# Three instead of two last expert blocks scattered by one-hot products in a four-layer graph network

## The chip, the cores and the metric

The kernel runs on one NeuronCore of one Trainium2 chip. The metric is the time of one execution on the device in microseconds; lower is better.

## The reference

A graph network of 625 nodes with 256 features and 20000 edges has four layers. Each layer adds a graph convolution of the normalised features to them, and then a feed-forward part with experts, again of the normalised features. In layers l0, l1 and l3 each node goes to two of eight experts, picked by a router:

```python
x = x + gnn(layernorm(x), edges)
x = x + ffn(layernorm(x))

# ffn of l0 and l1; l3 has silu(x w1) * (x w3) in place of gelu
top_w, top_i = top_k(x @ Wg + bg, 2)         # per node
w_dense = sum(one_hot(top_i, 8) * softmax(top_w))
for e in range(8):
    h = gelu(x @ W1[e] + b1[e])              # 256 -> 1024 (l3: 682)
    out += w_dense[:, e] * (h @ W2[e] + b2[e])
```

In l2 the router picks the same two experts for all nodes, and that layer has no part in the change. All data are float32.

## The kernel before

The nodes lie in T = 5 tiles of R = 125 rows. The engines run separate programs, tied by semaphores that are written out by hand; nothing reorders the instructions of an engine.

The expert part of l0, l1 and l3 is called a stage here (`sparse_experts`; q is 0, 1, 2). The 1250 pairs of a node and an expert are sorted by expert into slots, each expert's share padded to blocks of 128 slots; 17 blocks (`TOKEN_BLOCKS`) hold any outcome. All engines then go over the blocks through `token_blocks`: blocks 0 to 2 are written out, a hardware loop of `LOOPED` rounds does two blocks a round, and the last blocks are written out again. In one block

- SyncE (`load_blocks`) loads the expert's two weight matrices into WA and WB, and the 128 input rows into XR;
- TensorE (`block_of_tokens`, L944) multiplies the rows with the first matrix, in 4 jobs (l3: 6); ScalarE applies Gelu (in l3 Silu, and VectorE multiplies by the gate); L902 (`turn_rows`) transposes the rows of the next block; L965 multiplies with the second matrix into the bank YB;
- VectorE copies YB to YO (L1796), and SyncE stores YO to the DRAM tensor `slot_results`, two blocks later in its own program.

Blocks 0 to 2 get their rows not by DMA but by products with one-hot matrices PM, which VectorE writes (`permutation`, L1721). The blocks from `LATE` on are not stored. For them PM is written a second time (in block 1), `late_slots` (L911, in block 2) multiplies it with weights and node numbers, and `late_weights` makes of that the weight of each slot. When such a block is done, VectorE writes the one-hot matrix SS (`late_rows`, L1751), weighs YB and splits it into two parts YH and YL (`weighted`, L1730 and L1732), and TensorE adds SS times both parts to the five tiles OUT in PSUM (`scatter`, L922: 5 tiles times 2 parts). `scatter` of a late block stands between the first and the second product of the block after it; that of the last block stands at the end.

The results in DRAM come back by ten indirect DMAs (two slots for each of five tiles), which GpSimd issues when all stores of the stage have landed (`move_rows`, L563). VectorE adds them to the features X with their weights (L1803, ten of them), after its part of the last block, then adds OUT (L1808, five), and then the next layer's normalisation begins. TensorE does work of the next layer that needs no features, then warm-up products whose results nobody reads (`keep_warm`, L667), and then waits for the normalised features with a transpose (`turn`, L652); the first product behind that is the wide one of L659.

Of the kernel before, what the change touches and what calls it, by code (L numbers as in the profile page):

```python
# [23 lines left out]
R, T = 125, 5  # L24
# [24 lines left out]

SLOTS = 128  # L50
TOKEN_BLOCKS = (2 * N - EXPERTS) // SLOTS + EXPERTS
LOOPED = (TOKEN_BLOCKS - 5) // 2
TURNED_FROM = 3
LATE = TOKEN_BLOCKS - 2
GATHERS = LATE + 1
TURNED = [(TOKEN_BLOCKS - TURNED_FROM) // 2, (TOKEN_BLOCKS - TURNED_FROM + 1) // 2]
STORED = [(LATE + 1) // 2, LATE // 2]
INFO = 2 * EXPERTS + 2
# [42 lines left out]
def graph_network(nc, a, out):  # L101
    with ExitStack() as ctx:
# [65 lines left out]
        rden = sb("rden", [R, T, 8])  # L168
        ON = SG[0:R, 1, SLOTS:SLOTS + D]
        AB = SG[:, :, :].rearrange("p a n -> p (a n)")[:, 384:384 + KC * R].rearrange("p (c n) -> p c n", n=R)  # L170
        ADX = sb("ADX", [P, KC, P + 8])
        WAX = sb("WAX", [P, KC, P])
        EDR = sb("EDR", [R, T, 8])
        EDN = sb("EDN", [R, T, 8])
        ST = sb("ST", [R, T, 6])
# [22 lines left out]
        WT = HT[0:EXPERTS, 7, :].rearrange("p (t r) -> p t r", r=R)  # L198

        ZH, ZL = sb("ZH", [R, T, D], F32R), sb("ZL", [R, T, D], F32R)  # L200
        PM = sb("PM", [R, T, 2 * SLOTS], F32R)

        BL = 18
        slot_work = [KT[0:R, 1, k * BL * 2 * T:(k + 1) * BL * 2 * T].rearrange("p (b t) -> p b t", b=BL) for k in range(2)]
# [23 lines left out]
        EOB = sb("EOB", [P, BL])  # L228
        EOU = sb("EOU", [P, BL], U32)
        EOH = sb("EOH", [P, BL, EXPERTS])  # L230
        TI = sb("TI", [P, 2, INFO])
        TW8 = sb("TW8", [P, 2, 2 * EXPERTS])
        WSL = sb("WSL", [P, 3])
        deg = sb("deg", [R, T])
        dinv = sb("dinv", [R, T])
# [20 lines left out]

        HB = [PS[:, 0, :], PS[:, 1, :]]
        GB = PS[:, 2, :].rearrange("p (f n) -> p f n", f=KC)
        IB = PS[:, 4, 0:2 * INFO].rearrange("p (b n) -> p b n", b=2)
        YB = PS[:, 3, :]  # L260
        OUT = [PS[:, 5 + t // 2, (t % 2) * D:(t % 2 + 1) * D] for t in range(T)]

# [165 lines left out]
        @block.sync  # L428
        def _(sp):
            sp.dma_start(src_i, a["src"]).then_inc(in_edges, 16)  # L430
            sp.dma_start(dst_i, a["dst"]).then_inc(in_edges, 16)
            sp.dma_start(X[:, :, :], a["x"]).then_inc(in_x, 16)
            sp.wait_ge(rows_zero, 1)
            sp.dma_start(XS.rearrange("(b p) d -> p b d", p=SLOTS),
                         zero_rows.unsqueeze(1).broadcast_to([P, TOKEN_BLOCKS, D])).then_inc(rows_cleared, 16)

            def load_blocks(name, w1, w2):

                q, jobs, jbase = STAGE[name], JOBS[name], JBASE[name]
                sp.wait_ge(blocks_known, q + 1)  # L440

                def load(b, c, i):
                    e = sp.value_load(EOU[0:1, bass.ds(b, 1)], min_val=0, max_val=EXPERTS - 1)
                    if c >= 2:

                        sp.wait_ge(hidden, jobs * b + (jbase - jobs))
                    if c >= TURNED_FROM:
                        sp.wait_ge(rows_sent, 16 * 2 * T * (q + 1))
                        sp.dma_start(XR[:, c % 2, :], XS[bass.ds(b * SLOTS, SLOTS), :]).then_inc(in_XR[c % 2], 16)
                    sp.dma_start(WA[c % 2][:, 0:W1_COLS[name]], w1[e]).then_inc(in_WA[c % 2], 16)  # L450
                    if c >= 2:

                        sp.wait_ge(yb_ready, b + (TOKEN_BLOCKS * q - 1))
                    if name == "l3":
                        sp.dma_start(WB[c % 2][:, 0:5 * D], w2[e, :, 0:5 * D]).then_inc(in_WB[c % 2], 16)
                        sp.dma_start(WB[c % 2][0:HID3[5], 5 * D:6 * D], w2[e, 0:HID3[5], 5 * D:6 * D])\
                          .then_inc(in_WB[c % 2], 16)
                    else:
                        sp.dma_start(WB[c % 2][:, 0:8 * D], w2[e]).then_inc(in_WB[c % 2], 16)
                    if c >= 2:  # L460

                        sp.wait_ge(y_copied, b + (LATE * q - 1))
                        sp.dma_start(YS[bass.ds(b * SLOTS - 2 * SLOTS, SLOTS), :], YO[:, c % 2, :])\
                          .then_inc(y_stored[c % 2], 16)

                token_blocks(sp, load)

            load_blocks("l0", a["l0_w1"], a["l0_w2"])
            load_blocks("l1", a["l1_w1"], a["l1_w2"])

            sp.wait_ge(picked, 1)
            for k in range(2):
                e = sp.value_load(I8[0:1, 0, k:k + 1], min_val=0, max_val=EXPERTS - 1)
                sp.dma_start(WA[k][:, 0:1024], a["l2_w1"][e]).then_inc(in_WA[k], 16)
                sp.dma_start(WB[k][:, 0:1024], a["l2_w2"][e]).then_inc(in_WB[k], 16)
                sp.dma_start(B1S[:, k, :], a["l2_b1"][e]).then_inc(in_sel[k], 16)
            load_blocks("l3", a["l3_w13"], a["l3_w2"])
            sp.wait_ge(x_ready, 1)
            sp.dma_start(out, X[:, :, :]).then_inc(out_sent, 16)
            sp.wait_ge(out_sent, 16)  # L480
# [164 lines left out]
        def _(pe):  # L645
# [212 lines left out]
            def sparse_experts(name):  # L858
# [47 lines left out]
                def late_slots():  # L906

                    pe.wait_ge(perm_ready, 3 * q + 3)
                    for k in range(2):
                        for t in range(T):  # L910
                            last = pe.matmul(IB[:, k, :], PM[:, t, k * SLOTS:(k + 1) * SLOTS], WDT[:, t, :],  # L911
                                             start=(t == 0), stop=(t == T - 1))
                    last.then_inc(info_ready, 1)

                def scatter(b):

                    done = 2 * q + b - LATE + 1
                    pe.wait_ge(info_done, done)
                    pe.wait_ge(y_parts, done)
                    for t in range(T):  # L920
                        for part in (YH, YL):
                            last = pe.matmul(OUT[t][0:R, :], SS[:, t * R:(t + 1) * R], part[:, :],  # L922
                                             start=False, stop=False, skip_group_check=True)
                    last.then_inc(scattered, 1)

                def block_of_tokens(b, c, i):
# [8 lines left out]
                    for j in range(jobs):  # L935
# [9 lines left out]
                                                 WA[s][:, f * n1 + at:f * n1 + at + w], XB[:, s, f, :],  # L945
                                                 start=(f == 0), stop=(f == KC - 1))
                        last.then_inc(hid_ready, 1)
                    if last_block:
                        scatter(b - 1)
                    if c == 0:  # L950
                        gather(1, [0, 1])
# [7 lines left out]
                    for m, w in enumerate(hid):  # L959
                        if name == "l3" or m % 2 == 0:  # L960
                            job = m if name == "l3" else m // 2
                            pe.wait_ge(hidden, jobs * b + (jbase + job + 1))
                        if c >= 1 and m == 0 and not last_block:
                            pe.wait_ge(y_copied, b + LATE * q)
                        last = pe.matmul(YB[:, 0:D], HT[0:w, m, 0:SLOTS], WB[s][0:w, m * D:(m + 1) * D],  # L965
                                         start=(m == 0), stop=(m == len(hid) - 1))
# [378 lines left out]
        def _(dve):  # L1345
# [366 lines left out]
            def sparse_experts(name, source):  # L1712
# [13 lines left out]
                def weighted(b, col):  # L1726

                    dve.wait_ge(yb_ready, b + (TOKEN_BLOCKS * q + 1))
                    own.wait()
                    own.step(v.tensor_scalar(YH[:, :], YB[:, 0:D], WSL[:, col:col + 1], None, ALU.mult))  # L1730
                    own.wait()
                    v.scalar_tensor_tensor(YL[:, :], YB[:, 0:D], WSL[:, col:col + 1], YH[:, :].bitcast(F32),  # L1732
                                           ALU.mult, ALU.subtract).then_inc(y_parts, 1)
                    dve.wait_ge(y_parts, 2 * q + col + 1)

                def late_weights():

                    dve.wait_ge(info_ready, q + 1)
                    own.step(v.tensor_copy(TI[:, :, :], IB[:, :, :]))
                    own.wait()  # L1740
                    own.step(v.tensor_tensor(
                        TW8[:, :, :].rearrange("p b (h e) -> p b h e", h=2),
                        TI[:, :, 0:2 * EXPERTS].rearrange("p b (h e) -> p b h e", h=2),
                        EOH[:, LATE:LATE + 2, :].unsqueeze(2).broadcast_to([P, 2, 2, EXPERTS]), ALU.mult))
                    own.wait()
                    own.step(v.tensor_reduce(WSL[:, 0:2], TW8[:, :, :], AX.X, ALU.add))
                    own.wait()

                def late_rows(k):
# [4 lines left out]
                def block_of_tokens(b, c, i):  # L1754
# [3 lines left out]
                    if c < 2:  # L1758

                        dve.wait_ge(gathered, GATHERS * q + c + 1)  # L1760
                        permutation(LATE if c else 1, 0)
                        permutation(LATE + 1 if c else 2, 1).then_inc(perm_ready, 1)
                    if name == "l3":
                        for j in range(jobs):
                            w = HID3[j]
# [4 lines left out]
                        late_weights()  # L1770
                    if late:
                        if b > LATE:
                            dve.wait_ge(scattered, 2 * q + 1)
                        late_rows(b - LATE)
                    if name == "l0" and isinstance(b, int):

                        t = b if b < 3 else b - TOKEN_BLOCKS + T
                        dve.wait_ge(lnc_ln, T + t + 1)
# [24 lines left out]
                        own.step(v.scalar_tensor_tensor(X[:, t, :], VS[:, t, k * D:(k + 1) * D], TWM[:, t, k:k + 1],  # L1803
                                                        X[:, t, :], ALU.mult, ALU.add))
                own.wait()
                dve.wait_ge(scattered, 2 * (q + 1))
                for t in range(T):
                    own.step(v.tensor_tensor(X[:, t, :], X[:, t, :], OUT[t][0:R, :], ALU.add))  # L1808
                own.wait()
# [273 lines left out]
```

## Time and profile before

| | |
|---|---|
| time, median of 3 runs | 1208.86 us (1208.28 to 1209.62) |
| the profiled execution's own time | 1208.7 us |
| its span, first to last instruction | 1206.5 us |
| mean granted TensorE clock, share of full speed | 0.919 |
| busy: TensorE products, VectorE, ScalarE, GpSimd | 1078.2, 574.1, 413.3, 221.9 us |

The span lies 2.2 us below the time of the same execution; what lies around it belongs to the start and the end. Busy times of different engines overlap, so they don't add up to the span. A granted clock of 1.0 is 2.4 GHz, 0.5 is 1.2 GHz; a value between them is a mean over a stretch.

### The profile page before, as it was taken

To read this page: it belongs to the slowest core of one execution; us is meant where nothing else is said; L and a number is where in the kernel's file an instruction comes from. 1 tells how busy PE (TensorE), PEld (TensorE's weight loads), DVE (VectorE), ACT (ScalarE), POOL (GpSimd) and SP (SyncE) were. 2 spreads that over 40 slices of the span, in tenths; PEclk is the share of its full clock that TensorE was granted. 3 is DMA by queue.
4 is the path that set the end of the run, shared out by engine and by line. 5 is a ranking of instruction groups with operands and counts; after the bars stand their busy time and mean duration, and the time that the engine had idled before them with its cause. 6 is when DMAs were issued, how large, how long until landed. Compare 5 with 4: busy or idle time off the path is not lost.

```text
span 1206.5 us, 20994 instructions
## 1 busy us (share of the span) xinstructions
PE 1078.2 (89%) x7516; PEld 922.7 (76%) x7516; DVE 574.1 (48%) x1778; ACT 413.3 (34%) x985; POOL 221.9 (18%) x202
## 2 busy tenths in 40 slices
PE   9999898989989999877889999767768998999995
PEld 9999476675789899856789999555557778888884
DVE  8998562643654200558652001466764346322223
ACT  1001463544633333248324444165631110222220
POOL 2000030000015200435130002255531010300004
PEclk9999899999998999977879999866659998999998
DMA  6000010000019899300058997100002000877772
GB/s 190 1 1 1 1 36 1 35 0 18 1 36 324 304 329 320 113 0 2 1 195 299 319 317 244 27 1 1 1 1 70 1 1 11 282 264 249 262 272 78
DMA packets 40999, 139.04 MB, mean 115 GB/s; under 512 B 9482, under 2 KB 24074, under 8 KB 29924
## 3 DMA queue, kind: packets, MB, share of 16 engines
q1 hardware_dynamic: 31744, 124.28, 29.3%
q0 software_dynamic: 9184, 13.83, 4.0%
q8 instruction: 43, 0.70, 0.2%
q14 instruction: 28, 0.22, 0.1%
HBM read 125.42 MB, written 12.61 MB: 114 GB/s over the span
## 4 chain that ended last, share of the span: by engine, by line
PE 72%; DVE 14%; issue 4%; POOL 3%; ACT 3%; DMA 2%; POOLq 0%; DVEq 0%; SPq 0%; ACTq 0%
PE PS L944 16%; PE PS L965 12%; PE PS L718 8%; PE PS L682 6%; PE PS L732 6%; PE PS L659 5%; PE PS L667 5%; PE PS L708 3%; POOL VS L563 3%; PE PS L800 2%; DVE WA L1470 2%; PE PS L892 1%; PE PS L854 1%; DMA slot_results<-row_space 1%; PE PS L652 1%
## 5 line engine op out<-in xcount | busy, mean ns | idle before, releaser
L944 PE MATMUL PS<-XB,WA 128*128 128x128 f32 (+1 forms) x1904 | 236.8, 283 | 3.3 <-ACT XB L1235 1.3
L944 PEld LDWEIGHTS PS<-XB,WA 128*128 128x128 f32 (+1 forms) x1904 | 227.9, 190 | 14.8 <-issue 8.0
L965 PE MATMUL PS<-WB,HT 128*128 128x256 f32 x748 | 173.6, 382 | 1.9 <-DVE row_space L1796 1.9
L965 PEld LDWEIGHTS PS<-WB,HT 128*128 128x128 f32 x748 | 136.7, 190 | 23.7 <-issue 7.9
L718 PE MATMUL PS<-ident,WB 125*125 125x125 f32 x600 | 117.4, 337 | 41.8 <-DVE WA L1470 28.4
L718 PEld LDWEIGHTS PS<-ident,WB 125*125 125x125 f32 x600 | 94.5, 231 | 66.1 <-issue 60.5
L1250 ACT ACTIVATE HT<-PS,WA 128x128 f32<-128x128 f32 x272 | 85.0, 364 | 147.0 <-PE PS L944 147.0
L1796 DVE COPY row_space<-PS 128x256 f32<-128x256 f32 x45 | 19.1, 424 | 229.2 <-PE PS L965 229.0
L667 PE MATMUL PS<-ident 128*128 128x128 f32 x880 | 114.5, 294 | 5.0 <-POOL ident L490 2.2
L667 PEld LDWEIGHTS PS<-ident 128*128 128x128 f32 x880 | 112.0, 210 | 6.1 <-POOL ident L490 2.2
L1160 ACT ACTIVATE WB<-WB,nmx 125x625 f32<-125x625 f32 x120 | 97.5, 812 | 54.7 <-PE PS L718 30.6
L682 PE MATMUL PS<-HT 125*125 125x313 f16 x800 | 109.3, 297 | 3.3 <-DVE HT L1394 2.8
L682 PEld LDWEIGHTS PS<-HT 125*125 125x125 f16 x800 | 106.7, 136 | 5.9 <-DVE HT L1394 3.4
L563 POOL DMA_INDIRECT VS<-slot_results,POSL x30 | 37.0, 1235 | 351.8 <-DMA slot_results<-row_space 343.5
L584 POOL TENSOR_TENSOR KT<-LNC,HT 125x625 f32<-125x625 f32 x60 | 83.9, 1400 | 91.3 <-DVE mx L1459 43.7
L732 PE MATMUL PS<-WA,VS 125*64 125x125 f32 (+1 forms) x1200 | 79.7, 333 | 4.0 <-ACT WA L1169 3.1
L1459 DVE CUSTOM_DVE_ANT_0 WB<-PS,LNC 125x625 f32<-125x625 f32 x60 | 48.6, 809 | 58.8 <-PE PS L708 55.2
L1169 ACT ACTIVATE WA<-PS 125x625 f32<-125x625 f32 x80 | 55.2, 690 | 59.5 <-PE PS L718 59.3
L732 PEld LDWEIGHTS PS<-WA,VS 125*64 125x64 f32 (+1 forms) x1200 | 64.0, 154 | 12.7 <-ACT WA L1169 4.0
L1245 ACT ACTIVATE SG<-PS 128x128 f32<-128x128 f32 x102 | 28.2, 277 | 115.8 <-PE PS L944 115.8
L1767 DVE TENSOR_TENSOR HT<-PS,SG 128x128 f32<-128x128 f32 x102 | 29.5, 290 | 70.4 <-ACT SG L1245 70.4
L1393 DVE TENSOR_SCALAR HT<-iota_n,row_space 125x626 f16<-125x626 f16 x160 | 59.9, 374 | 0.7 <-PE PS L682 0.5
(330 smaller groups left out, 1251.1 us busy)
## 6 DMA issues: line engine op xcount, KB each, us to landing
WB<-in_l_w SPq DMA_DIRECT2D x34, 1024.0 KB
WA<-in_l_w SPq DMA_DIRECT2D x17, 1364.0 KB, 6.0
WA<-in_l_w SPq DMA_DIRECT2D x17, 1030.0 KB, 5.1
WA<-in_l_w SPq DMA_DIRECT2D x17, 1028.0 KB, 6.2
WB<-in_l_w SPq DMA_DIRECT2D x17, 640.0 KB
slot_results<-row_space SPq DMA_DIRECT2D x45, 128.0 KB, 5.5
row_space<-slot_rows SPq DMA_DIRECT2D x42, 128.0 KB, 2.1
slot_rows<-KT SPq DMA_DIRECT2D x1, 2176.0 KB, 21.6
```

Source lines behind the costliest of these rows:

```text
L563: pool.indirect_dma_start(VS[:, t, k * D:(k + 1) * D], None, YS, bass.IndirectOffsetOnAxis(ap=POSL[:, t, k:k + 1], axis=0))\
L584: nc.gpsimd.tensor_tensor(SC[k % 2], lnc[:, t, 0:N], HT[0:R, (4 if name == "l1" else 0) + h, :], ALU.add).then_inc(source_terms, 1)
L659: last = pe.matmul(slot[0:rows_out, lo:lo + w], lhs[c], rhs[c][:, lo:lo + w], start=(c == 0), stop=(c == len(lhs) - 1))
L667: pe.matmul(bank, ident[:, :], ident[:, :], start=True, stop=True)
L682: last = pe.matmul(PS[0:R, bank, 0:HALF], OHD[:, n % RING, t * R:(t + 1) * R], OHS[:, n % RING, 0:HALF], start=(b == 0), stop=(b == GROUP ...
L718: last = pe.transpose(G5[0:R, s, 0:R], PR[:, k % 2, s * R:(s + 1) * R], ident[0:R, 0:R])
L732: last = pe.matmul(YT[t % 2][j * dh:(j + 1) * dh, c, :], VS[:, s, h * dh:(h + 1) * dh], turned_probs(g * per + j, per)[:, s, :], start=(s ...
L944: last = pe.matmul(HB[j % 2][0:w, k * SLOTS:(k + 1) * SLOTS], WA[s][:, f * n1 + at:f * n1 + at + w], XB[:, s, f, :], start=(f == 0), stop= ...
L965: last = pe.matmul(YB[:, 0:D], HT[0:w, m, 0:SLOTS], WB[s][0:w, m * D:(m + 1) * D], start=(m == 0), stop=(m == len(hid) - 1))
L1160: act.activation(PR[:, k % 2, :], SM[:, k % 2, :], ACT.Exp, bias=nmx[:, k % 2:k % 2 + 1], accum_out=den[:, t, h:h + 1]).then_inc(prob, 1)
L1250: last = act.activation(HT[:, m, 0:SLOTS], HB[j % 2][:, k * SLOTS:(k + 1) * SLOTS], ACT.Gelu, bias=WA[s][:, 2048 + m:2049 + m])
L1393: v.tensor_scalar(OHD[:, n % RING, :], iota_n[0:R, 0:N + 1], dst_f[:, n:n + 1], None, ALU.is_equal)
```

## The change

`LATE` goes from 15 to 14, so that blocks 14, 15 and 16 instead of 15 and 16 are scattered by products, and blocks 0 to 13 instead of 0 to 14 are stored. The loop has five rounds instead of six, and blocks 13 to 16 instead of 15 and 16 are written out behind it. PM, TI, TW8 and the bank IB grow to three blocks. Room for that comes from ADX and WAX, two buffers of the next layer's attention weights, which move into columns of HT that the experts leave unused. SyncE's program leaves out the store in block 16. VectorE writes one permutation more in block 1. `scatter` now stands in blocks 15 and 16. A preparation of the next layer (LNC2) stays with the blocks that had it.

```diff
-LOOPED = (TOKEN_BLOCKS - 5) // 2
+LOOPED = (TOKEN_BLOCKS - 7) // 2
 TURNED_FROM = 3
-LATE = TOKEN_BLOCKS - 2
-GATHERS = LATE + 1
+LATES = 3
+LATE = TOKEN_BLOCKS - LATES
+GATHERS = TOKEN_BLOCKS - 1
...
-        ADX = sb("ADX", [P, KC, P + 8])
-        WAX = sb("WAX", [P, KC, P])
+        ADX = HT[:, 0, SLOTS:SLOTS + KC * (P + 8)].rearrange("p (c n) -> p c n", c=KC)
+        WAX = HT[:, 1, SLOTS:SLOTS + KC * P].rearrange("p (c n) -> p c n", c=KC)
...
-        PM = sb("PM", [R, T, 2 * SLOTS], F32R)
+        PM = sb("PM", [R, T, LATES * SLOTS], F32R)
...
-        IB = PS[:, 4, 0:2 * INFO].rearrange("p (b n) -> p b n", b=2)
+        IB = PS[:, 4, 0:LATES * INFO].rearrange("p (b n) -> p b n", b=LATES)
...
-                    if c >= 2:
+                    if c >= 2 and not (isinstance(b, int) and b - 2 >= LATE):
                         sp.wait_ge(y_copied, b + (LATE * q - 1))
                         sp.dma_start(YS[bass.ds(b * SLOTS - 2 * SLOTS, SLOTS), :], YO[:, c % 2, :])\
...
                     pe.wait_ge(perm_ready, 3 * q + 3)
-                    for k in range(2):
+                    for k in range(LATES):
                         for t in range(T):
                             last = pe.matmul(IB[:, k, :], PM[:, t, k * SLOTS:(k + 1) * SLOTS], WDT[:, t, :],
...
-                    done = 2 * q + b - LATE + 1
+                    done = LATES * q + b - LATE + 1
...
-                    if last_block:
+                    after_late = isinstance(b, int) and b > LATE
+                    if after_late:
                         scatter(b - 1)
...
-                        if c >= 1 and m == 0 and not last_block:
+                        if c >= 1 and m == 0 and not after_late:
                             pe.wait_ge(y_copied, b + LATE * q)
...
                         permutation(LATE if c else 1, 0)
-                        permutation(LATE + 1 if c else 2, 1).then_inc(perm_ready, 1)
+                        if c == 1:
+                            permutation(LATE + 1, 1)
+                        permutation(LATE + 2 if c else 2, 2 if c else 1).then_inc(perm_ready, 1)
...
                         if b > LATE:
-                            dve.wait_ge(scattered, 2 * q + 1)
+                            dve.wait_ge(scattered, LATES * q + b - LATE)
                         late_rows(b - LATE)
-                    if name == "l0" and isinstance(b, int):
+                    if name == "l0" and isinstance(b, int) and (b < 3 or b >= TOKEN_BLOCKS - 2):
...
-                dve.wait_ge(scattered, 2 * (q + 1))
+                dve.wait_ge(scattered, LATES * (q + 1))
```

The other lines of the diff put LATES in place of 2 in the same way.

## Rows read from the trace of the kernel before

**Rows 1.** The page's chain that ended last, share of the span by engine.
```profile
PE 72%; DVE 14%; issue 4%; POOL 3%; ACT 3%; DMA 2%; POOLq 0%; DVEq 0%; SPq 0%; ACTq 0%
```

**Rows 2.** Timeline, end of stage l0: start us, us, engine, line, operation.
```profile
476.42 0.40 SPq L463 DMA_DIRECT2D slot_results<-row_space  x1
...
494.01 0.19 PEld L922 LDWEIGHTS PS<-YH,SS 128*125 128x125 f32 x1
...
495.18 3.33 PEld L965 LDWEIGHTS PS<-WB,HT 128*128 128x128 f32 x16
...
499.53 0.48 DVE L1732 SCALAR_TENSOR_TENSOR YL<-PS,WSL,YH 128x256 fp32r<-128x256 f32 x1
...
503.75 6.86 PE L667 MATMUL PS<-ident 128*128 128x128 f32 x60
```

**Rows 3.** Chain of waits, end of stage l0: start us, us, what.
```profile
483.74 4.94 DMA slot_results<-row_space
...
488.98 1.36 POOL VS L563
...
503.03 4.17 DMA VS<-slot_results,POSL
...
508.26 1.75 DVE X L1808 x5
```

**Rows 4.** Timeline, end of stage l1.
```profile
755.17 0.48 DVE L1732 SCALAR_TENSOR_TENSOR YL<-PS,WSL,YH 128x256 fp32r<-128x256 f32 x1
...
764.99 1.74 DVE L1808 TENSOR_TENSOR X<-X,PS 125x256 f32<-125x256 f32 x5
```

**Rows 5.** Timeline, end of stage l3.
```profile
1191.41 0.48 DVE L1732 SCALAR_TENSOR_TENSOR YL<-PS,WSL,YH 128x256 fp32r<-128x256 f32 x1
...
1191.93 4.33 DVE L1803 SCALAR_TENSOR_TENSOR X<-VS,TWM,X 125x256 f32<-125x256 f32 x8
...
1197.53 1.74 DVE L1808 TENSOR_TENSOR X<-X,PS 125x256 f32<-125x256 f32 x5
```

**Rows 6.** Timeline, block 2 of stage l0, TensorE.
```profile
388.26 1.26 PE L911 MATMUL PS<-WDT,PM 125*128 125x18 f32 x10
...
389.38 3.70 PE L965 MATMUL PS<-WB,HT 128*128 128x256 f32 x16
```

**Rows 7.** Timeline, block 1 of stage l3, VectorE and TensorE.
```profile
1044.30 2.04 DVE L1721 TENSOR_SCALAR PM<-iota_s,slot_of 125x128 fp32r<-125x128 f32 x10
...
1046.59 4.01 PE L944 MATMUL PS<-XB,WA 128*128 128x128 f32 x32 [0.69 <-DVE HT L1767]
```

**Rows 8.** Windows, TensorE: stretch, length, PE busy, granted clock, DMA.
```profile
359.30:361.10 1.80, 0.01 (x1) 1.00 0.77 315
...
362.10:365.50 3.40, 2.77 (x14) 0.50 1.00 375
...
396.90:398.80 1.90, 0.06 (x1) 1.00 0.68 285
...
398.80:402.30 3.50, 3.49 (x16) 1.00 0.33 104
...
510.60:515.50 4.90, 0.01 (x1) 1.00 0.00 0
...
515.50:522.40 6.90, 6.08 (x16) 0.51 0.00 0
...
766.20:772.30 6.10, 0.07 (x2) 0.67 0.00 0
```

**Rows 9.** Whole chain of waits: the wide products of two stages.
```profile
122.27 8.92 PE PS L659 x32
...
518.58 4.34 PE PS L659 x8
```

**Rows 10.** Windows, end of stage l0: engines' busy time, then clock, DMA.
```profile
482.00:490.00 8.00, 8.00 (x55) 7.43 (x54) 2.57 (x5) 2.84 (x10) 1.02 (x1) 1.00 0.70 270
...
490.00:496.00 6.00, 6.00 (x49) 5.79 (x48) 1.40 (x3) 2.50 (x8) 4.78 (x5) 1.00 0.28 68
```

More of the change, by code:

```diff
@@ L230, in graph_network @@
         EOH = sb("EOH", [P, BL, EXPERTS])
-        TI = sb("TI", [P, 2, INFO])
-        TW8 = sb("TW8", [P, 2, 2 * EXPERTS])
+        TI = sb("TI", [P, LATES, INFO])
+        TW8 = sb("TW8", [P, LATES, 2 * EXPERTS])
         WSL = sb("WSL", [P, 3])
@@ L1733, in weighted @@
                                            ALU.mult, ALU.subtract).then_inc(y_parts, 1)
-                    dve.wait_ge(y_parts, 2 * q + col + 1)
+                    dve.wait_ge(y_parts, LATES * q + col + 1)
                 def late_weights():
@@ L1743, in late_weights @@
                         TI[:, :, 0:2 * EXPERTS].rearrange("p b (h e) -> p b h e", h=2),
-                        EOH[:, LATE:LATE + 2, :].unsqueeze(2).broadcast_to([P, 2, 2, EXPERTS]), ALU.mult))
+                        EOH[:, LATE:TOKEN_BLOCKS, :].unsqueeze(2).broadcast_to([P, LATES, 2, EXPERTS]), ALU.mult))
                     own.wait()
-                    own.step(v.tensor_reduce(WSL[:, 0:2], TW8[:, :, :], AX.X, ALU.add))
+                    own.step(v.tensor_reduce(WSL[:, 0:LATES], TW8[:, :, :], AX.X, ALU.add))
                     own.wait()
```

## The prediction

> **What bounds the kernel now.** I read the chain of waits first, then the timeline at the end of each expert stage, then the timeline of the first blocks, and last the windows with the granted clock. The chain is TensorE for 72% of the span [rows 1]; inside an expert stage it is TensorE alone. At the end of a stage it leaves TensorE: in stage l0 it runs over the store of block 14 (issued at 483.74, landed 4.94 later), ten gathers on GpSimd from 488.98 and the last gather's landing (503.03 + 4.17 = 507.20), and only then come the last additions and L1808 at 508.26 [rows 3]. The reader should see that the last block was done long before: VectorE had split its result by 499.53 + 0.48 = 500.01 and could have begun the ten additions L1803 [rows 2]. So the late end costs something only where the gathers land after those additions need them.
>
> **How much the gathers cost, stage by stage.** Ten additions one behind the other take 0.541 each (eight in 4.33 [rows 5]), 5.4 us in all. Without any wait L1808 could start 5.4 us after the split of the last block.
> - l0: 500.01 + 5.4 = 505.4; it starts at 508.26 [rows 2, 3]. Wait: 2.8.
> - l1: 755.17 + 0.48 + 5.4 = 761.1; it starts at 764.99 [rows 4]. Wait: 3.9.
> - l3: 1191.41 + 0.48 + 5.4 = 1197.3; it starts at 1197.53 [rows 5]. Wait: 0.2.
> The most that the change can take off is thus 6.9 us, and almost nothing of it in l3.
>
> **What moving the gathers does.** The last stored block becomes 13 instead of 14. In l0 its store is issued at 476.42 [rows 2], 7.3 us ahead of block 14's. With the same 4.94 to land, the gathers start near 481.7; the old ten took from 488.98 to 503.03 and 4.17 to land [rows 3], so the last lands near 499.9, before VectorE has left the last block. The same 7 to 9 us apply in l1 and l3. All three waits go, and what is last next is VectorE's own row of ten additions. What the earlier gathers could collide with is the last block's weights. DMA is 0.70 busy in 482 to 490 while those load, and 0.28 in 490 to 496 with gathers alone [rows 10]: 5.6 + 2.2 = 7.8 us of work in 8 us, so the loads are still in by about 490, when the last block begins. Cost: nothing; if they were late, TensorE would wait by that much. Dropping one 128 KB store a stage, the slightly wider TI, TW8 and WSL work and the two buffers moved into free columns of HT I cost at nothing: these sit off TensorE's path (in block 2 of l0 VectorE is on it, but its work there is the same instructions, a few columns wider).
>
> **What it adds on TensorE's path.**
> - A third scatter in each stage: ten products between the first and the second product of block 15. In block 16 their weight loads run from 494.01 until those of the second product start at 495.18, 1.17 us [rows 2]. They need the split of block 14, done about a microsecond into block 15's first product, so there is no wait. SS for block 15 must wait for this scatter, but it has the whole second product to be written in. +1.17 a stage.
> - Five more products in late_slots: ten take from 388.26 to 389.38 [rows 6], 0.112 each. +0.56 a stage.
> - Five more one-hot writes to PM in block 1, at 2.04 / 10 = 0.20 each: +1.0 on VectorE [rows 7]. In l0 and l1 nothing of VectorE is wanted by TensorE until block 2's second product, many microseconds later: nothing. In l3 the gate products of block 1 are queued behind these writes on VectorE, and TensorE already stands 0.69 for them (and restarts at 1046.59 [rows 7]): the full +1.0. From there on TensorE is the chain to the end of the stage, so nothing gives it back.
> - Two more blocks are written out instead of looped. Blocks 15 and 16 were written out before, and the chain runs through block 15 into the store of 483.74 without a break on TensorE [rows 3]: nothing.
>
> The sum: l0 1.17 + 0.56 = 1.73 against 2.8, so -1.1; l1 1.73 against 3.9, so -2.1 (rounded from 2.14); l3 1.73 + 1.0 = 2.7 against 0.2, so +2.5. Together -0.65 us before what follows.
>
> **The clock behind the stage end.** After l0's stage TensorE runs 60 warm-up passes (503.75 to 510.61 [rows 2]), then stands 4.9 us until the node features are normalised, and then runs at 0.51 of full clock, so mostly at 1.2 GHz, for the next 6.9 us [rows 8]. After l1's stage it stands 6.1 us [rows 8]. The change shortens both: warm-up ends 1.7 later, the features come 1.1 and 2.1 earlier. Gaps left: 4.9 - 1.7 - 1.1 = 2.1 and 6.1 - 1.7 - 2.1 = 2.3 us. What a 2 us gap does the trace does not settle: one of 1.90 before 398.8 left the clock at 1.00; one of 1.80 before 361.1 was followed by 0.50 from 362.1 on, a microsecond after work had resumed [rows 8]. Price if it stays at 2.4 GHz: the wide product takes 4.34 for eight where 32 at full clock took 8.92, or 2.23 for eight [rows 9]: 2.1 saved. The transposes ahead of it, at the warm-up passes' 6.86 / 60 = 0.114 each [rows 2], come to 1.1 for ten instead of about twice that, of which the copies behind them hide a little: 0.9, an estimate. So 3.0 a stage at one end, nothing at the other. I take a fall that comes somewhat after the restart, as before 362.1, which frees a part of the transposes only: half of 0.9 a stage, -0.9 for both.
>
> In the Trainium skill, "TensorE: Matmul & The Clock Gate", section "Why this matters for your kernels", gaps without TensorE work between bursts of matmuls are what drops the clock to half, and short ones should not. By that rule both gaps would leave the clock up and the sum would be the first rival's. The trace agrees for the gap before 398.8 and not for the one before 361.1.
>
> Forecast: -0.65 - 0.9 = -1.55. Against the profiled execution (1208.7, of which the span is 1206.5) that is 1207.15; the median shown is 0.16 above that execution, so **1207.3 us**. A measurement of this kernel tells about 0.2% (2.4 us) from no change; the forecast lies within that.
>
> **Rivals.**
> 1. The clock stays up. For: the 1.90 gap; against: the 1.80 gap. At one stage end: -0.65 - 3.0 = -3.65, 1205.2; at both -6.65, 1202.2. Chance 0.28, the greater part for one.
> 2. The gathers don't come off the end, so that the change does not do what it says: their start is bound by something other than block 14's store, or they run so slowly beside the loads that the last still lands after the additions want it. It decides from a landing later than about 506.7 in l0 (499.9 expected). Then l0 and l1 keep their L1808 where it was and l3 still pays: +2.5, 1211.4, slower than before. Against: GpSimd waits for nothing but the store before 488.98 [rows 3]. Chance 0.07.
> 3. The longer stall of l3's block 1 pulls the clock down. TensorE then stands 0.7 + 1.0 = 1.7 us, about the gap before 361.1. The 32 passes that follow in 4.01 at full clock [rows 7] would take twice as long at half of it, +4.0 if all of them are hit; I take half, +2.0. With -0.65 that is +1.35, 1210.2. Against: the stall of 0.69 left no mark. Chance 0.12.
> 4. The forecast, with anything from 1206.3 to 1209: chance 0.53.
>
> The range for 8 in 10: from 1203.5 (most of the first rival) to 1210.6 (the third in, the second out); the forecast's own is 1206.3 to 1209. Faster by over 0.2% (below 1206.4): the first rival's 0.28 and a little of the forecast's, 0.36. Slower by over 0.2% (above 1211.3): half the second, some of the third with a fall behind it, 0.08. Within: 0.56.
>
> **What the changed profile would show.** GpSimd's first gather in l0 about 7 us before block 15's end, near 482, and no addition L1803 waiting for a gather. L1808 5.4 us behind the last split in all three stages. L922 with 90 products (45 each with YH and YL), L911 with 45, L1721 with 90 writes. In l3's block 1 a restart of L944 behind VectorE with 1.7 idle instead of 0.69. TensorE idle for 2.1 and 2.3 us ahead of L652 in the two stage ends, and the clock there. Wrong would be: a landing that still ends the stage, a stall of L944 or L965 in blocks 15 and 16 on weights, or a clock that differs elsewhere because everything has shifted by a microsecond or two, which I can't work out.

## The result, and the profile after

The changed kernel takes 1203.78 us (median of 20 runs, 1201.21 to 1207.5) beside 1208.40 for the kernel before (20 runs, 1204.38 to 1211.13): ratio 0.9966, 95% interval 0.9956 to 0.9977, that is -4.1 us (-5.3 to -2.8). The prediction was 1207.3, -1.55. The time lies at the lower edge of the range and outside the forecast's own 1206.3 to 1209; "faster by over 0.2%" had a chance of 0.36.

The profiled execution took 1202.45 (span 1200.7, mean granted clock 0.926 where it was 0.919). Line numbers are 1 to 4 higher than before: L922 is now L923, L944 L945, L965 L967, L652 L653, L659 L660, L1803 L1807, L1808 L1812, L911 L912, L1721 L1723.

The chain by engine, which answers to [rows 1]: GpSimd and the DMAs all but leave it.
```profile
PE 77%; DVE 16%; issue 3%; ACT 2%; POOL 1%; DVEq 0%; ACTq 0%; POOLq 0%
```

The end of stage l0, timeline of all engines (start us, us, engine, line, operation, in brackets the idle time and what ended it), beside [rows 2, 3]:
```profile
480.17 0.43 SPq L464 DMA_DIRECT2D slot_results<-row_space  x1
486.65 1.36 POOL L564 DMA_INDIRECT VS<-slot_results,POSL  x1 [84.72 <-DMA slot_results<-row_space]
...
500.68 1.25 POOL L564 DMA_INDIRECT VS<-slot_results,POSL  x1 [0.30 <-issue]
504.57 0.48 DVE L1734 SCALAR_TENSOR_TENSOR YL<-PS,WSL,YH 128x256 fp32r<-128x256 f32 x1
505.09 5.45 DVE L1807 SCALAR_TENSOR_TENSOR X<-VS,TWM,X 125x256 f32<-125x256 f32 x10
...
510.57 1.74 DVE L1812 TENSOR_TENSOR X<-X,PS 125x256 f32<-125x256 f32 x5
...
517.86 1.29 PE L653 MATMUL PS<-ident,Z 125*128 125x125 f32 x10 [2.22 <-DVE Z L1375]
...
519.98 2.42 PE L660 MATMUL PS<-XT,HT 128*128 128x512 f32 x8 [0.83 <-ACT XT L1144]
```
The ten additions stand in one group with no wait in brackets; the last gather, issued at 500.68, lands 4.1 us after that, at 504.7, before the first addition begins. TensorE's idle time ahead of the transposes (L653) is 2.22, and the wide product takes 2.42 instead of 4.34 [rows 9].

The end of stage l1, the same view, beside [rows 4]:
```profile
751.68 0.48 DVE L1734 SCALAR_TENSOR_TENSOR YL<-PS,WSL,YH 128x256 fp32r<-128x256 f32 x1
752.20 5.45 DVE L1807 SCALAR_TENSOR_TENSOR X<-VS,TWM,X 125x256 f32<-125x256 f32 x10
...
757.68 1.75 DVE L1812 TENSOR_TENSOR X<-X,PS 125x256 f32<-125x256 f32 x5
...
764.96 1.28 PE L653 MATMUL PS<-ident,Z 125*128 125x125 f32 x10 [2.22 <-DVE Z L1375]
...
767.08 3.82 PE L660 MATMUL PS<-XT,HT 128*128 128x512 f32 x8 [0.83 <-ACT XT L1144]
```
The idle time is the same to 0.01, but here the clock falls behind the restart. The windows (length, PE busy, granted clock, DMA), beside [rows 8], show it: 1.00 in l0, about 0.75 in l1.
```profile
515.60:518.00 2.40, 0.18 (x2) 1.00 0.00 0
518.00:521.00 3.00, 2.17 (x13) 1.00 0.00 0
...
765.00:768.00 3.00, 2.17 (x11) 0.75 0.00 0
768.00:772.00 4.00, 4.00 (x14) 0.76 0.00 0
```

Stage l3, block 1 and the end, beside [rows 5, 7]: 15 PM writes, 1.67 of idle time, the 32 passes still in 4.01, and no wait before L1812.
```profile
1035.80 3.02 DVE L1723 TENSOR_SCALAR PM<-iota_s,slot_of 125x128 fp32r<-125x128 f32 x15
...
1039.07 4.01 PE L945 MATMUL PS<-XB,WA 128*128 128x128 f32 x32 [1.67 <-DVE HT L1771]
...
1186.19 5.44 DVE L1807 SCALAR_TENSOR_TENSOR X<-VS,TWM,X 125x256 f32<-125x256 f32 x10
...
1191.66 1.74 DVE L1812 TENSOR_TENSOR X<-X,PS 125x256 f32<-125x256 f32 x5
```

Blocks 2 and 3 of l0, TensorE's timeline, beside [rows 6]:
```profile
389.20 1.82 PE L912 MATMUL PS<-WDT,PM 125*128 125x18 f32 x15
390.87 3.70 PE L967 MATMUL PS<-WB,HT 128*128 128x256 f32 x16
...
400.83 5.38 PE L967 MATMUL PS<-WB,HT 128*128 128x256 f32 x16 [2.38 <-DVE row_space L1800]
```
The second product of block 3 waits 2.38 for VectorE's copy and then takes 5.38. Before, it waited 1.85 and took 3.69 (the stretch from 398.80 in [rows 8]):
```profile
398.81 3.69 PE L965 MATMUL PS<-WB,HT 128*128 128x256 f32 x16 [1.85 <-DVE row_space L1796]
```
The prediction has no term for that.

### The profile page after: what moved, and what is told of

Same layout as the page of the kernel before. It is cut to its first block, busy times and chain, and to the rows that moved or that the text cites. A ratio compares the mean times of both kernels' runs of the same rounds, so it can differ in the third digit from the quotient of the medians.

```text
span 1200.7 us, 20932 instructions
## 1 busy us (share of the span) xinstructions
PE 1076.0 (90%) x7561; PEld 922.3 (77%) x7561; DVE 581.4 (48%) x1799; ACT 414.7 (35%) x985; POOL 221.5 (18%) x202
## 4 chain that ended last, share of the span: by engine, by line
PE 77%; DVE 16%; issue 3%; ACT 2%; POOL 1%; DVEq 0%; ACTq 0%; POOLq 0%
PE PS L945 19%; PE PS L967 14%; PE PS L719 8%; PE PS L683 6%; PE PS L668 5%; PE PS L733 5%; PE PS L660 5%; PE PS L709 3%; PE PS L801 2%; DVE WA L1472 2%; DVE WB L1461 2%; PE PS L855 1%; PE PS L893 1%; DVE X L1807 1%; DVE XT L1857 1%
## 5 line engine op out<-in xcount | busy, mean ns | idle before, releaser
L945 PE MATMUL PS<-XB,WA 128*128 128x128 f32 (+1 forms) x1904 | 237.0, 283 | 4.3 <-DVE HT L1771 1.7
L945 PEld LDWEIGHTS PS<-XB,WA 128*128 128x128 f32 (+1 forms) x1904 | 228.0, 190 | 15.9 <-issue 8.0
L967 PE MATMUL PS<-WB,HT 128*128 128x256 f32 x748 | 175.3, 385 | 2.4 <-DVE row_space L1800 2.4
L967 PEld LDWEIGHTS PS<-WB,HT 128*128 128x128 f32 x748 | 137.9, 191 | 24.7 <-issue 8.4
L1395 DVE TENSOR_SCALAR HT<-iota_n,row_space 125x626 f16<-125x626 f16 x160 | 62.8, 392 | 0.7 <-PE PS L683 0.5
```

Of the source, the lines that this page charges most:

```text
L945: last = pe.matmul(HB[j % 2][0:w, k * SLOTS:(k + 1) * SLOTS], WA[s][:, f * n1 + at:f * n1 + at + w], XB[:, s, f, :], start=(f == 0), stop= ...
L1395: v.tensor_scalar(OHD[:, n % RING, :], iota_n[0:R, 0:N + 1], dst_f[:, n:n + 1], None, ALU.is_equal)
```

## The experiments

Two more profiles came from both kernels run again unchanged, so that there are two of each. Stretches are measured from the start of a stage's first expert product to the start of its L1812 (L1808 before), in us:

| stretch | before, twice | changed, twice | mean difference | predicted |
|---|---|---|---|---|
| start to l0's experts | 365.4, 365.4 | 366.2, 366.7 | +1.05 | 0 |
| l0's experts | 142.9, 143.4 | 144.4, 144.4 | +1.25 | -1.1 |
| between l0's and l1's | 115.2, 110.6 | 107.5, 107.5 | -5.35 | -0.45 |
| l1's experts | 141.5, 141.9 | 139.6, 139.6 | -2.1 | -2.1 |
| between l1's and l3's | 266.2, 266.9 | 265.1, 265.4 | -1.3 | -0.45 |
| l3's experts | 166.3, 166.8 | 168.9, 168.7 | +2.2 | +2.5 |
| to the end | 9.0, 9.0 | 9.0, 9.0 | 0 | 0 |

The sum is -4.2, as are the spans (1206.5 and 1204.0; 1200.7 and 1201.4). What the clock does behind a stage end is read in all profiles as one number, from the start of the ten transposes (L653) to the start of the products behind the wide one:

| kernel | idle ahead, l0 and l1 | transposes and wide product, l0 and l1 |
|---|---|---|
| before | 4.93, 6.03 | 7.22, 6.90 |
| before, again | 5.39, 6.03 | 7.06, 7.10 |
| changed | 2.22, 2.22 | 4.37, 5.77 |
| changed, again | 2.22, 2.22 | 4.37, 5.77 |
| two late blocks in l3 | 2.22, 2.21 | 7.13, 5.76 |
| l3's writes later | 2.21, 2.21 | 6.06, 5.77 |
| vectors spread later | 2.22, 2.21 | 7.18, 5.75 |
| changed, long gaps | 5.80, 5.80 | 7.18, 7.53 |
| before, short gaps | 2.25, 2.54 | 6.72, 4.37 |
| gathers held back | 3.92, 3.69 | 6.52, 7.10 |
| before, gaps filled | 0.81, none | 4.37, 4.31 |
| changed, gaps filled | 0.65, 0.64 | 4.37, 4.37 |
| all together | 0.65, 0.66 | 4.37, 4.37 |

Where this stretch took 4.37, the granted clock was 1.00 over all of it; where it took 7.18, 0.53; where 5.77, 0.70. A fall that lasts longer takes a little more: the eight products behind this stretch take 1.93 to 1.96 in most profiles, but 2.42 in l0 of "before, short gaps", 2.36 in l1 of "changed, long gaps", and 2.70 and 2.07 in "gathers held back".

**Long gaps in the changed kernel.** The warm-up products ahead of both stage ends cut back.
```diff
-turn(Z, TURN["l1g"], ln_out, OUTS["l1g"] + 1, 30)
+turn(Z, TURN["l1g"], ln_out, OUTS["l1g"] + 1, 14)
-turn(Z, TURN["l2g"], ln_out, OUTS["l2g"] + 1, 30)
+turn(Z, TURN["l2g"], ln_out, OUTS["l2g"] + 1, 14)
```


> The changed kernel with 14 instead of 30 warm-up products ahead of the transposes at the ends of stages l0 and l1, so that TensorE stands 16 x 0.229 = 3.7 us longer there: 5.9 us instead of 2.2. The features come no later. Theory 1, that most of the gain is TensorE's clock behind these two gaps: the clock is at half for the transposes and the wide product again, 3.0 us lost at l0's end and 1.1 to 3.0 at l1's, so 1207 to 1209, near the kernel before. Theory 2, that the gain is the gathers' wait alone: no change, 1203.8.

Measured: 1205.70 us, ratio 0.9978 (0.9965 to 0.9991), 1.9 above the changed kernel (1.4 by the ratios, which set each kernel against runs of the kernel before taken beside it), between the two theories. TensorE's timeline shows the restart at half clock at l0:
```profile
516.46 2.35 PE L653 MATMUL PS<-ident,Z 125*128 125x125 f32 x10 [5.80 <-DVE Z L1375]
519.59 4.21 PE L660 MATMUL PS<-XT,HT 128*128 128x512 f32 x8 [0.78 <-ACT XT L1144]
```
So by the whole time the short gaps give the changed kernel about 1.9, less than the 4.0 that its own two profiles show (2.8 and 1.2 in the table); other profiles with the gaps of 2.2, below, restart at half clock in l0. Part of the loss is hidden in this profile: block 3 of l0 took 3.69 here, where the changed kernel's profiles have 5.38.

**Short gaps in the kernel before**, with its gathers as late as ever: 42 and 47 warm-up products in place of 30 and 30 in the same two lines.

> The kernel before, with 42 and 47 instead of 30 warm-up products at the ends of stages l0 and l1, so that the gaps of 4.9 and 6.1 us shrink to 2.1 and 2.2 us while the gathers stay late. Theory 1 (the clock): 3 to 5 us faster than before, 1203.5 to 1205.5, with L652 and L659 mostly at full clock. Theory 2 (the gathers): no change, 1208.4.

Measured: 1205.85 (1198.33 to 1210.48), ratio 0.9977 (0.9952 to 1.0003): -2.8, with an interval that includes no change. In its profile the clock falls behind 2.25 idle at l0 (the transposes still mostly at full clock, the wide product at 0.50) and stays up behind 2.54 at l1:
```profile
516.49 1.54 PE L652 MATMUL PS<-ident,Z 125*128 125x125 f32 x10 [2.25 <-DVE Z L1373]
518.82 4.61 PE L659 MATMUL PS<-XT,WAX 128*128 128x512 f32 x8 [0.78 <-ACT XT L1142]
...
770.65 1.29 PE L652 MATMUL PS<-ident,Z 125*128 125x125 f32 x10 [2.54 <-DVE Z L1373]
772.76 2.42 PE L659 MATMUL PS<-XT,WAX 128*128 128x512 f32 x8 [0.83 <-ACT XT L1142]
```
So gaps of this size sometimes cost nothing and sometimes the whole price (at l0 2.35 in the table and 0.5 in the products behind), with or without the change.

**Gaps filled in the kernel before**: 49 and 54 warm-up products in the same two lines.

> The kernel before with 49 and 54 warm-up products in place of 30 and 30 at the two stage ends, so that about 0.6 us of the gaps of 4.9 and 6.1 is left; the gathers still end the stages. It gives the price of the clock in the kernel before, without the change. Theory A (the stage work is as the prediction summed it, -0.65, and only the clock's share was sized too small): the filled kernel with the change stands at 0.9931 of before, so this one must stand 0.65 us above it: -7.7 us, 0.9937. Theory B (the price is the prediction's 3.0 a stage, and what is left of 0.9931 is something else that the change takes off): -6.0 us, 0.9950. Theory C (the price is only about 1.5 a stage): -3 us, 0.9975.

Measured: 1200.58 (1192.22 to 1209.83), ratio 0.9941 (0.9915 to 0.9966), -7.1 us. TensorE's timeline at both ends:
```profile
515.59 1.28 PE L652 MATMUL PS<-ident,Z 125*128 125x125 f32 x10 [0.81 <-DVE Z L1373]
517.70 2.42 PE L659 MATMUL PS<-XT,WAX 128*128 128x512 f32 x8 [0.83 <-ACT XT L1142]
...
765.33 1.23 PE L652 MATMUL PS<-ident,Z 125*128 125x125 f32 x10
767.39 2.42 PE L659 MATMUL PS<-XT,WAX 128*128 128x512 f32 x8 [0.83 <-ACT XT L1142]
```
They take 4.37 and 4.31, against a mean of 7.07 over the four of the kernel before: 2.7 a stage, 5.4 for both. More than that is inside the interval but not shown. Theory C, with 1.5 a stage, is out by the rows and by the interval; A (0.9937) and B (0.9950) both lie in the interval. The twelve runs spread over 17.6 us; what moves them isn't shown.

**Gaps filled in the changed kernel**: 37 and 37 products in the same lines.

> The changed kernel with 37 instead of 30 warm-up products ahead of the transposes of l1g and l2g: 1.6 us of the 2.2 us gap are filled. With gaps of 2.2 us the traces so far show the transposes and the wide product in all states: 1.29 and 2.42, 1.28 and 3.82, 1.54 and 4.61, 2.35 and 4.22. Theory 1 (a gap of that length drops the clock in a part of the executions): with 0.6 us left it stays up each time, 1.5 us a stage on average, 1200.8, and the runs spread less. If what drops it is something else than this gap: 1203.8.

Measured: 1198.97 (1198.43 to 1202.21), ratio 0.9931 (0.9919 to 0.9943), 4 to 5 below the changed kernel. By the table's means over the five profiles with gaps of 2.2 (5.82 and 5.76, against 4.37), 1.4 a stage were still to be had, 2.8, near the -3 expected. TensorE's timeline:
```profile
518.11 1.28 PE L653 MATMUL PS<-ident,Z 125*128 125x125 f32 x10 [0.65 <-DVE Z L1375]
520.23 2.42 PE L660 MATMUL PS<-XT,HT 128*128 128x512 f32 x8 [0.83 <-ACT XT L1144]
```
Beside the filled kernel before (0.9941) the change is worth 0.0010, about 1.2 us; the two intervals together leave some 3 us either way. Filling the gaps takes 7.1 off the kernel before and 4.2 off the changed one, so by the whole times some 2.9 of the change's 4.1 go with the gaps, as uncertain as that difference. The expected smaller spread isn't shown: 3.8 us over six runs here, but 17.6 in the filled kernel before.

**Gathers held back** until block 14 has been scattered, so that the change's work stays and its gain on the waits goes.
```diff
+                pool.wait_ge(scattered, LATES * q + 1)
                 for t in range(T):
                     for k in range(2):
...
```


> The changed kernel, but GpSimd holds its gathers until the scatter of block 14 is done, so all added work stays and only the head start of the gathers goes. From the changed kernel's trace: gathers start at 492.1 instead of 486.7 in l0, the last lands near 511.2, L1812 starts 1.7 later; in l1 1.9 later, in l3 0.5 later: +4.1 us. The gaps grow from 2.2 to about 4, so by theory 1 the clock falls behind them as well, +3 to +5 more: 1211 to 1213, slower than the kernel before. If the clock doesn't follow the gap: 1207.9. If the head start is worth nothing: 1203.8.

Measured: 1210.01 (1205.47 to 1213.65), ratio 1.0019 (0.9999 to 1.0038), 6.2 above the changed kernel. The stages grow by 1.7, 1.8 and 0.2 (1.7, 1.9 and 0.5 expected), and the clock falls behind the longer gaps. VectorE's timeline shows the wait back in its place:
```profile
505.73 4.34 DVE L1808 SCALAR_TENSOR_TENSOR X<-VS,TWM,X 125x256 f32<-125x256 f32 x8
...
511.87 1.00 DVE L1808 SCALAR_TENSOR_TENSOR X<-VS,TWM,X 125x256 f32<-125x256 f32 x2 [1.80 <-DMA VS<-slot_results,POSL]
512.91 1.75 DVE L1813 TENSOR_TENSOR X<-X,PS 125x256 f32<-125x256 f32 x5
```
This is the way of the prediction's second rival (1211.4); the change avoids it. The waits and the idle time that comes with them are what the change gains on.

**Vectors spread later.** `spread_vectors`, VectorE's preparation of the next attention, moved from block 2 to block 13, out of the row that block 3's copy waits for.
```diff
-                    if name != "l3" and isinstance(b, int) and b == 2:
+                    if name != "l3" and isinstance(b, int) and b == LATE - 1:
```


> The changed kernel with the preparation of the next layer's attention vectors (spread_vectors) in block 13 instead of block 2. In l0's block 3 TensorE waited 2.4 us for VectorE to copy block 2's result behind that preparation (1.9 before the change), and the clock fell behind that wait, 1.7 us more in the changed kernel's profile. If both are real costs of the change and nothing else is late there: 2.4 to 4.1 us faster than the changed kernel, 1199.7 to 1201.4. If another wait takes its place: 1203.8.

Measured: 1202.12 (1198.88 to 1204.06), ratio 0.9943 (0.9922 to 0.9964), 1.7 below the changed kernel (2.8 by the ratios; 2.4 to 4.1 expected). Blocks 2 and 3, TensorE's timeline: no wait, 3.62 instead of 5.38.
```profile
392.56 3.70 PE L967 MATMUL PS<-WB,HT 128*128 128x256 f32 x16
...
399.98 3.62 PE L967 MATMUL PS<-WB,HT 128*128 128x256 f32 x16
```
Stage l0's experts take 140.0 here, 4.4 less; that profile's restart behind l0 was at half clock (7.18 in the table), which hides part of it.

**Two late blocks in l3, three elsewhere**: the counts of blocks, the permutation and the weights made to depend on the stage. The core of the edit:
```diff
-                    for k in range(LATES):
+                    for k in range(LATES_OF[q]):
...
-                        if c == 1:
+                        if c == 1 and LATES_OF[q] == 3:
                             permutation(LATE + 1, 1)
```


> Three late blocks in l0 and l1, two in l3 as before the change. If the three terms of the sum add up as they were worked out, l3 loses its third scatter (1.17), five products of late_slots (0.56) and five writes to PM (1.0) and gets back a gather wait of 0.2: 2.5 us faster than the changed kernel, 1201.3, with L1808's stage 166.3 instead of 168.9 us long from the first product of block 0. If the third block costs l3 nothing: 1203.8.

Measured: 1203.07 (1200.27 to 1205.31), ratio 0.9959 (0.9945 to 0.9972). The stage is shorter as expected (166.6 against 168.8), and its timeline is that of before again, the wait for the last gather included:
```profile
1043.17 4.01 PE L947 MATMUL PS<-XB,WA 128*128 128x128 f32 x32 [0.69 <-DVE HT L1774]
...
1193.47 1.00 DVE L1810 SCALAR_TENSOR_TENSOR X<-VS,TWM,X 125x256 f32<-125x256 f32 x2 [0.78 <-DMA VS<-slot_results,POSL]
```
The whole time shows only 0.7 of the 2.2. Where the other 1.5 went these runs don't tell; its profile had a restart at half clock behind l0, 2.8 above the changed kernel's, behind the same 2.22 of idle time:
```profile
519.11 2.34 PE L655 MATMUL PS<-ident,Z 125*128 125x125 f32 x10 [2.22 <-DVE Z L1377]
522.23 4.17 PE L662 MATMUL PS<-XT,HT 128*128 128x512 f32 x8 [0.78 <-ACT XT L1146]
```

**l3's writes later**: the same 15 writes to PM, but behind block 1's gate products.
```diff
-                        permutation(LATE if c else 1, 0)
...
+                        if c == 0 or name != "l3":
+                            place_rows()
...
+                    if c == 1 and name == "l3":
+                        place_rows()
```


> The changed kernel, but in l3 VectorE writes the 15 one-hot matrices of the late blocks behind the gate products of block 1 instead of ahead of them; late_slots in block 2 is their only reader. If TensorE's stall of 1.67 us in block 1 comes from that order alone, it goes: 1.7 us faster than the changed kernel, 1202.1. If the stall moves into block 2 (late_slots waiting for PM): 1203.8.

Measured: 1201.99 (1200.15 to 1202.77), ratio 0.9949 (0.9937 to 0.9961), 1.8 below the changed kernel. The stall is gone, 48 passes in one group, and the stage takes 166.9 instead of 168.8:
```profile
1037.21 5.86 PE L945 MATMUL PS<-XB,WA 128*128 128x128 f32 x48
1043.00 3.05 PE L967 MATMUL PS<-WB,HT 128*128 128x256 f32 x12
```

**All together**: two late blocks in l3, its writes later, the vectors later, the gaps filled.

> All four together: two late blocks in l3, its one-hot writes behind the gate products, the attention vectors prepared in block 13, and 37 warm-up products. By the terms: l3 2.5 and a stall of 0.7 that was there before the change, the vectors 1.7 (measured) to 4.1, the filled gaps 0 to 3: 6 to 10 us faster than the changed kernel, 1194 to 1198. If the savings only move the clock's falls elsewhere, 1200 or more.

Measured: 1191.93 (1190.44 to 1193.81), ratio 0.9871 (0.9855 to 0.9887), -15.6 us: faster than both kernels, and than expected. Of the 10.3 between its span (1190.4) and the changed kernel's, l0's experts hold 4.5, l3's 3.4, the stretch from l1 to l3 3.0 (1.4 of it in the restart; the rest isn't explained), and the other stretches take 0.6 back.

**Both kernels again.**

> The kernel before, unchanged, for a second profile and to see how far two sets of runs of the same kernel lie apart: ratio 1.000 within 0.0015. Stage l1's attention, from the last additions of stage l0 to the first expert product of l1, took 115.1 us in the profile of before and 107.5 to 112.0 in the others, with the same instructions. If that is chance, the second profile of before shows something between 107 and 113; if it is a trait of the kernel before, 115 again.

Measured: 1211.45 (1206.15 to 1213.66), ratio 1.0022 (1.0008 to 1.0037). The stretch between l0's and l1's experts took 110.6, so the 115.2 of the first profile is no trait of the kernel. The same program against itself came out 2.6 us apart, more than its interval allows: all intervals here are somewhat too narrow, and differences of 2 us between sets prove little without the rows.

> The changed kernel, unchanged, for a second profile with gaps of about 2.2 us at both stage ends: ratio 0.9966 within its interval. If the fall of the clock in block 3 of stage l0 is a trait of the change, L967 takes over 5 us there again and waits about 2.4 us; if it is chance, 3.7.

Measured: 1204.22 (1202.56 to 1207.29), ratio 0.9957 (0.9940 to 0.9974). Block 3 of l0 and both restarts repeat the first profile to 0.02.

## Why the prediction was off, point by point

**The gathers come off the end: right.** They left the chain, L1812 begins 5.5 us behind the last split in all three stages, and held back they cost 6.2. The first gather came at 486.65 and not near 482: block 13's store was issued 3.75 later than block 13's before (0.8 ahead of the stage, 0.56 for the added products, 2.2 in block 3: 3.6 of it), landed after 5.52 instead of 4.94, and GpSimd's first gather began 0.96 behind the landing instead of 0.30. There was room: the last gather landed at 504.7, and the last addition begins at 510.1. No product of blocks 15 and 16 waited for weights in any stage.

**The work on TensorE's path: right for l1 (-2.1) and l3 (+2.2 for +2.5), missed in l0 (+1.25 for -1.1).** The third scatter took 1.19 in the chain (1.17 forecast), the five products of late_slots 0.56. As written, the three stages add up to -0.7 and not to -0.65, which changes nothing here. The step that failed in l0 says that VectorE's work in block 2 "is the same instructions, a few columns wider" and costs nothing. From the copy of TI to the copy for block 3 that row took 9.20 instead of 8.68, 0.4 of it in other durations of the same three passes (last section), so the wait that already stood there grew from 1.85 to 2.38; the product behind it then fell to a clock of 0.68 and took 1.69 longer. Together 2.2; -1.1 and 2.2 make 1.1 of the 1.25. Moving that row away took both off, and the 1.85 that stood there before the change as well (140.0).

**l3's stall: right in size (1.67 for 1.7), and the third rival is out.** The 32 passes behind it took 4.01, as before. What that rival describes, a longer stall that pulls the clock down, came in block 3 of l0 instead, in both profiles of the changed kernel.

**The clock behind the stage ends: shorter gaps cost less, as forecast; where the clock falls, and so the size, was wrong.** The gaps came out at 2.22 (2.1 and 2.3 forecast), and the price of a restart at half clock is 2.7 (3.0 forecast). What failed is "I take a fall that comes somewhat after the restart ... half of 0.9 a stage, -0.9 for both": the profiles of the changed kernel show 2.8 and 1.2, 4.0 together (7.14 and 7.00 before, as means of two; 4.37 and 5.77 after). No fall came in l0; in l1 it came later than forecast, with the transposes at 1.28 and the fall inside the wide product (3.82). Over the five profiles with the same gap in kernels with the change the means are 5.82 and 5.76 against 7.07, so 1.25 and 1.3, 2.6 together. With -2.6 for -0.9 the sum is -3.25; that this lies inside the measured -5.3 to -2.8 is luck, as the 2.2 of block 3 are not in it. The first rival, that the clock stays up at one end or both, came true in l0 in both profiles of the changed kernel and in part in l1. By the rule of the Trainium skill that the prediction cited ("TensorE: Matmul & The Clock Gate", section "Why this matters for your kernels"), short gaps should leave the clock alone: the trace agrees for all six restarts behind a gap filled to 0.81 us or less, and for three of the twelve behind 2.21 to 2.54, not for the other nine.

**What stays open.** With the 2.2 of block 3, the sum would come to about -1, and 3 more are measured. In the four profiles the rest is made of restarts better than the mean (4.0 for 2.6), of -2.6 in the attention behind l0's restart (the stretch of -5.35 less the restart's 2.8), with the same instructions, and of +1.05 ahead of the experts of l0.

The +1.05 goes with the clock: between 340 and 366 us the granted clock was 0.92 and 0.93 in the two profiles of the kernel before and 0.83 and 0.84 in those of the changed one, but 0.83 also in the kernel before with short gaps (366.2 to l0's experts) and 0.92 in the changed kernel with l3's writes later (365.4). So both occur with and without the change; whether the change makes the lower clock likelier there (the nine profiles with it average 366.7, the four of the kernel before 365.6) isn't shown. The attention, without the restart, took 95.8 to 98.2 in twelve profiles, at a clock of 0.83 to 0.89, and 100.7 at 0.80 in the first of before; the four of the kernel before average 98.1, the nine with the change 96.9, and the second of before, 96.2, lies below six of these nine. Whether the change shifts the clock there or chance does isn't shown. The 20 runs of the changed kernel go the same way, from 1207.5 us at a mean clock of 0.921 to 1201.2 at 0.930.

## What to carry to other kernels

Where an engine idles at a stage end, price the restart of the clock behind the gap as its own term, at both levels, and close the gap wholly (here seven more warm-up products at each end, 4 to 5 us by the whole time, 2.8 by the rows) instead of trusting that a shorter one is free. A wait that already stands on the path is the place to look when work "a few columns wider" is added to the engine it waits for. And take an unchanged kernel along in every set: its 2.6 us against itself is the measure of what the whole time can tell; the rows tell stage by stage what it cannot.

## What the hardware did that was not expected

- The same idle time gave different restarts: behind 2.22 us, l0's took 4.37, 6.06, 7.13 and 7.18 in different profiles, while l1's took 5.75 to 5.77 in all five. So the length of the gap alone doesn't decide.
- A wait of half a microsecond more had a price of three times itself: L965 in block 3 of l0 took 3.69 behind a wait of 1.85 or 1.86 in all four profiles of the kernel before and its variants, and 5.16 to 5.38 behind 2.37 to 2.39 in six of seven with the change (3.69 in the one with the long gaps; the 5.16 is of a trace that shows 15 of the 16 products).
- VectorE's three passes over LNC in block 2 of l0 took 0.92, 0.81 and 0.49 before (2.22) and took 2.62 in the changed kernel (2.87 in its second profile), with the same shapes, as its timeline shows; why isn't shown.
```profile
392.04 0.49 DVE L1421 TENSOR_SCALAR KT<-LNC 125x625 f32<-125x625 f32 x1
392.56 1.27 DVE L1784 TENSOR_TENSOR LNC<-LNC,KT 125x625 f32<-125x625 f32 x1
393.75 0.86 DVE L1785 TENSOR_SCALAR LNC<-LNC 125x625 f32<-125x625 f32 x1
```
